# Attention scores as four 32-row tiles of 98 columns, the two images at partitions 0 and 64

### Which function is being tuned?

```python
def _L0_conv_ref(x, qkv_w, qkv_b, proj_w, proj_b, bias_table):   # WS = 7, NH = 4
    B, H, W, C = x.shape
    hd, N = C // nh, ws * ws                                      # 16, 49
    xw = x.reshape(B, H // ws, ws, W // ws, ws, C).transpose(0, 1, 3, 2, 4, 5).reshape(-1, N, C)
    qkv = xw @ qkv_w + qkv_b
    qkv = qkv.reshape(-1, N, 3, nh, hd).transpose(2, 0, 3, 1, 4)
    q, k, v = (qkv[0], qkv[1], qkv[2])
    attn = jnp.einsum('whqd,whkd->whqk', q, k) * hd ** (-0.5)
    attn = jax.nn.softmax(attn + rel_bias[None], axis=-1)
    out = jnp.einsum('whqk,whkd->whqd', attn, v)
    out = out.transpose(0, 2, 1, 3).reshape(-1, N, C) @ proj_w + proj_b
...
x = x + _L0_conv_ref(_gn(x), ...)
x = x + _L1_conv_ref(_gn(x), ...)      # 3x3 convolution, then a 1x1
```

### Which lines change?

Before, a window's scores of both images and all heads were one matmul: the queries of both images, laid out block-diagonally over 128 rows and 98 columns (`q_diag`), against keys copied once per head with the other heads' channels set to zero (4 x 49 columns). Now four matmuls take 32 rows each, one image and a pair of heads: 49 query columns against keys copied once per place in the pair (2 x 49 columns). The pair of heads chooses the PSUM bank, the image the partitions 0 to 48 or 64 to 112. So everything from the scores to the transposes has 113 partitions in place of 98. The scores are signalled and taken by halves of four windows in place of groups of two; ScalarE writes three tensors for the queries and keys in place of six.

```diff
+QP = C + TOK
...
-        k_bias = sb("k_bias", [128, NH])
+        k_bias = sb("k_bias", [128, 2])
...
-        rel_raw = sb("rel_raw", [2 * TOK, TOK, NH])
-        rel_bias = sb("rel_bias", [2 * TOK, 2, SC])
+        rel_raw = sb("rel_raw", [QP, TOK, NH])
+        rel_bias = sb("rel_bias", [QP, SC])
...
-                link(v.tensor_scalar(k_bias[:], head_mask[:], vec[:, BK:BK + 1], None, ALU.mult))
+                link(v.tensor_tensor(place_mask[:], head_mask[:, 0:2], head_mask[:, 2:4], ALU.add))
+                link(v.tensor_scalar(k_bias[:], place_mask[:], vec[:, BK:BK + 1], None, ALU.mult))
                 link(v.tensor_scalar(q_bias[:], vec[:, BQ:BQ + 1], float(HD) ** -0.5, None, ALU.mult))
-                for w in (0, 1):
-                    link(v.tensor_copy(rel_bias[:, w, :].rearrange("p (h k) -> p h k", h=NH),
-                                       rel_raw[:, ::-1, :].rearrange("p k h -> p h k")))
+                link(v.tensor_copy(rel_bias[:].rearrange("p (h k) -> p h k", h=NH),
+                                   rel_raw[:, ::-1, :].rearrange("p k h -> p h k")))
...
-            q_diag = sb("q_diag", [128, WPR, 2 * TOK], ctx=ph)
-            k_heads = sb("k_heads", [128, WPR, NH, TOK], ctx=ph)
+            q_all = sb("q_all", [128, WPR, TOK], ctx=ph)
+            k_heads = sb("k_heads", [128, WPR, 2, TOK], ctx=ph)
             v_heads = [sb(f"v_heads{i}", [2 * TOK, WPR, 128], ctx=ph) for i in (0, 1)]
-            prob = [sb(f"prob{i}", [2 * TOK, WPR, SC], ctx=ph) for i in (0, 1)]
+            prob = [sb(f"prob{i}", [QP, WPR, SC], ctx=ph) for i in (0, 1)]
             prob_t = sb("prob_t", [2 * TOK, WPR, 2, 2 * TOK], ctx=ph)
-            top = [sb(f"top{i}", [2 * TOK, WPR * NH], ctx=ph) for i in (0, 1)]
-            total = [sb(f"total{i}", [2 * TOK, WPR * NH], ctx=ph) for i in (0, 1)]
-            inv = [sb(f"inv{i}", [2 * TOK, WPR * NH], ctx=ph) for i in (0, 1)]
+            top = [sb(f"top{i}", [QP, WPR * NH], ctx=ph) for i in (0, 1)]
+            total = [sb(f"total{i}", [QP, WPR * NH], ctx=ph) for i in (0, 1)]
+            inv = [sb(f"inv{i}", [QP, WPR * NH], ctx=ph) for i in (0, 1)]
             att = sb("att", [128, ROWPOS], ctx=ph)
             in_parts = sb("in_parts", [128, NCH, 6], ctx=ph)
             norm1 = sb("norm1", [128, 2], ctx=ph)
...
-            S0, TAKEN0 = 4, 2
+            S0, TAKEN0 = 2, 2
...
                 def qk(R):
 
                     act.wait_ge(qk_done, 2 * R + 2)
-                    act.wait_ge(s_done, 4 * R + S0)
-                    for half in (0, 1):
-                        p = slice(C * half, C * half + C)
-                        act.activation(q_diag[p, :, TOK * half:TOK * half + TOK],
-                                       qkv_bank[0][p, 0:ROWPOS].rearrange("p (w n) -> p w n", n=TOK), ACT.Identity,
-                                       bias=q_bias[p, :], scale=float(HD) ** -0.5)
-                    for h in range(NH):
-                        ins = act.activation(k_heads[:, :, h, :],
+                    act.wait_ge(s_done, 2 * R + S0)
+                    act.activation(q_all[:], qkv_bank[0][:, 0:ROWPOS].rearrange("p (w n) -> p w n", n=TOK), ACT.Identity,
+                                   bias=q_bias[:], scale=float(HD) ** -0.5)
+                    for place in (0, 1):
+                        ins = act.activation(k_heads[:, :, place, :],
                                              qkv_bank[1][:, 0:ROWPOS].rearrange("p (w n) -> p w n", n=TOK), ACT.Identity,
-                                             bias=k_bias[:, h:h + 1], scale=head_mask[:, h:h + 1])
+                                             bias=k_bias[:, place:place + 1], scale=place_mask[:, place:place + 1])
                     ins.then_inc(qk_ready, 1)
...
                     for g in range(4):
                         act.wait_ge(t_done, 4 * R + g + 1)
-                        act.activation(prob_t[:, 2 * g:2 * g + 2, :, :].rearrange("p w e n -> p (w e n)"),
-                                       turn_bank[g % 2][0:2 * TOK, 0:2 * SC], ACT.Copy).then_inc(t_taken, 1)
+                        act.activation(prob_t[:, 2 * g:2 * g + 2, :, :].rearrange("p w e (i n) -> p (w e) i n", i=2),
+                                       turn_bank[g % 2][0:2 * TOK, :].rearrange("p (m i c) -> p m i c", m=4, i=2)[:, :, :, 0:TOK],
+                                       ACT.Copy).then_inc(t_taken, 1)
 
...
-                def scores(R, groups=range(4)):
+                def scores(R, half):
 
                     pe.wait_ge(qk_ready, R + 1)
-                    for g in groups:
-                        pe.wait_ge(s_taken, 4 * R + g + 1)
-                        for e in (0, 1):
-                            w = 2 * g + e
-                            ins = pe.matmul(score_bank[g % 2][0:2 * TOK, SC * e:SC * e + SC], q_diag[:, w, :],
-                                            k_heads[:, w, :, :].rearrange("p h k -> p (h k)"), start=True, stop=True)
-                        ins.then_inc(s_done, 1)
+                    pe.wait_ge(s_taken, 2 * R + half + 1)
+                    for e in range(HWIN):
+                        w = HWIN * half + e
+                        for n in range(4):
+                            image, hp = divmod(n, 2)
+                            p = slice(32 * n, 32 * n + 32)
+                            ins = pe.matmul(score_bank[hp][C * image:C * image + TOK, 2 * TOK * e:2 * TOK * e + 2 * TOK],
+                                            q_all[p, w, :], k_heads[p, w, :, :].rearrange("p h k -> p (h k)"),
+                                            start=True, stop=True)
+                    ins.then_inc(s_done, 1)
 
...
                         for e in (0, 1):
                             for hp in (0, 1):
                                 n = 2 * e + hp
-                                ins = pe.transpose(turn_bank[g % 2][0:2 * TOK, 2 * TOK * n:2 * TOK * n + 2 * TOK],
+                                ins = pe.transpose(turn_bank[g % 2][0:2 * TOK, 128 * n:128 * n + QP],
                                                    prob[b][:, 2 * g + e, 2 * TOK * hp:2 * TOK * hp + 2 * TOK],
-                                                   ident[0:2 * TOK, 0:2 * TOK])
+                                                   ident[0:QP, 0:QP])
                         ins.then_inc(t_done, 1)
 
...
                         if front:
-                            scores(R + 1, (0, 1))
+                            scores(R + 1, 0)
...
                         if front:
-                            scores(R + 1, (2, 3))
+                            scores(R + 1, 1)
...
                 def biased(R, b):
 
-                    for g in range(4):
-                        v.wait_ge(s_done, 4 * R + g + 1 + S0)
-                        v.tensor_tensor(prob[b][:, 2 * g:2 * g + 2, :],
-                                        score_bank[g % 2][0:2 * TOK, 0:2 * SC].rearrange("p (w c) -> p w c", w=2),
-                                        rel_bias[:], ALU.add).then_inc(s_taken, 1)
-                        if g % 2:
-                            h = g // 2
-                            v.wait_ge(s_taken, 4 * R + g + 1 + TAKEN0)
-                            v.tensor_reduce(top[b][:, HSC * h:HSC * h + HSC],
-                                            prob[b][:, HWIN * h:HWIN * h + HWIN, :].rearrange("p w (g k) -> p (w g) k", g=NH),
-                                            AX.X, ALU.max).then_inc(top_ready, 1)
+                    for h in (0, 1):
+                        v.wait_ge(s_done, 2 * R + h + 1 + S0)
+                        rows = prob[b][:, HWIN * h:HWIN * h + HWIN, :]
+                        for hp in (0, 1):
+                            cols = slice(2 * TOK * hp, 2 * TOK * hp + 2 * TOK)
+                            ins = v.tensor_tensor(rows[:, :, cols],
+                                                  score_bank[hp][0:QP, 0:2 * SC].rearrange("p (w c) -> p w c", w=HWIN),
+                                                  rel_bias[:, cols].unsqueeze(1).broadcast_to([QP, HWIN, 2 * TOK]), ALU.add)
+                        ins.then_inc(s_taken, 1)
+                        v.wait_ge(s_taken, 2 * R + h + 2)
+                        v.tensor_reduce(top[b][:, HSC * h:HSC * h + HSC],
+                                        rows.rearrange("p w (g k) -> p (w g) k", g=NH), AX.X, ALU.max)\
+                         .then_inc(top_ready, 1)
 
...
-                v.memset(q_diag[:], 0.0)
+                for scores in score_bank:
+                    v.memset(scores, 0.0)
```

More of the change, by code:

```diff
@@ L86, in build @@
         head_mask = sb("head_mask", [128, NH])
+        place_mask = sb("place_mask", [128, 2])
         v_mask = sb("v_mask", [2 * TOK, 2 * NH * HD])
@@ L190, in build @@
                                   [[NH, WS], [(2 * WS - 1) * NH, WS], [NH, WS], [1, NH]])
-                    p = TOK * half + WS * iq
+                    p = C * half + WS * iq
```

(10 more changed lines are left out.)

### What does the profiler show before the change?

How to read it: one execution, slowest core, us unless ns; L and a number is a source line. 1 busy time by engine, 2 the same in 40 slices (tenths; PEclk the granted TensorE clock), 3 DMA queues, 4 the chain that set the end, 5 groups by cost and what they waited for, 6 DMA issues and landing times. The chain is left out here.

```text
span 4917.3 us, 86610 instructions
## 1 busy us (share of the span) xinstructions
PE 4263.6 (87%) x27527; PEld 2757.0 (56%) x27527; DVE 3573.2 (73%) x7088; ACT 2186.0 (44%) x4451; POOL 2526.2 (51%) x1687
## 2 busy tenths in 40 slices
PE   2698988889989988898699999996999988888883
PEld 2577777777777777787344444443444434444431
DVE  4677777777777777775455555552899988988893
ACT  1444444444444444442122222223676766666661
POOL 1344444444444444442233343331788888888887
PEclk9999999999999999999899999997999999999996
DMA  6501111112111111111444444444454543544522
GB/s 116 110 16 42 31 44 44 43 44 44 36 22 43 31 44 44 43 31 30 112 121 118 122 122 121 118 121 70 69 71 58 91 63 58 97 58 58 97 32 43
DMA packets 629377, 328.81 MB, mean 67 GB/s; under 512 B 575516, under 2 KB 597020, under 8 KB 622860
## 3 DMA queue, kind: packets, MB, share of 16 engines
q1 hardware_dynamic: 516108, 298.49, 26.4%
q0 software_dynamic: 112896, 25.74, 6.0%
HBM read 185.52 MB, written 131.91 MB: 65 GB/s over the span
## 5 line engine op out<-in xcount | busy, mean ns | idle before, releaser
L1666 POOL DMA_INDIRECT y_out<-code_rows_d,code x768 | 1187.2, 1546 | 347.0 <-issue 211.8
L1111 PE MATMUL psum<-lev,mats 112*112 112x448 f32 (+1 forms) x2304 | 932.3, 561 | 33.8 <-DMA lev<-ctx_d 33.5
L519 POOL TENSOR_TENSOR prob<-prob,top 98x784 f32<-98x784 f32 x256 | 385.1, 1504 | 696.9 <-DVE top L813 696.9
L1111 PEld LDWEIGHTS psum<-lev,mats 112*112 112x112 f32 x2304 | 397.5, 175 | 521.1 <-issue 521.1
L527 POOL TENSOR_TENSOR prob<-prob,inv 98x784 f32<-98x784 f32 x256 | 382.0, 1514 | 350.2 <-DVE inv L834 350.2
L1756 DVE MAX8 best<-psum 128x8 f32<-128x512 f32 x784 | 501.0, 679 | 61.5 <-PE psum L1470 46.6
L1760 DVE FIND_INDEX8 code<-best,psum 128x8 uint32<-128x512 f32 x784 | 530.9, 688 | 0.0
L582 ACT ACTIVATE prob_t<-psum 98x392 f32<-98x392 f32 x512 | 227.4, 494 | 644.4 <-PE psum L666 644.4
L1467 PE MATMUL psum<-codes,x_s 64*128 64x512 f32 x1536 | 455.8, 670 | 59.3 <-DVE code L1760 34.3
L644 PE MATMUL psum<-k_heads,q_diag 128*98 128x196 f32 x2048 | 399.7, 339 | 104.8 <-ACT k_heads L568 52.2
L702 PE MATMUL psum<-x_hi,w_conv_hi 128*128 128x448 f32 x1008 | 418.8, 415 | 67.7 <-POOL x_lo L509 62.3
(11 more groups left out here) (200 smaller groups left out, 8349.3 us busy)
## 6 DMA issues: line engine op xcount, KB each, us to landing
ctx_d<-ctx_t SPq DMA_DIRECT2D x16, 1904.0 KB, 14.6
gated_d<-total SPq DMA_DIRECT2D x64, 420.0 KB, 3.0
x_in<-in_x SPq DMA_DIRECT2D x16, 1568.0 KB, 7.5
resid_d<-x SPq DMA_DIRECT2D x16, 1568.0 KB, 5.8
g_in<-gated_d SPq DMA_DIRECT2D x64, 392.0 KB
x_in<-resid_d SPq DMA_DIRECT2D x16, 1568.0 KB
out<-y_out SPq DMA_DIRECT2D x16, 1536.0 KB
bands_d<-in_taps SPq DMA_DIRECT2D x56, 378.0 KB, 6.6
```

The source lines that it names most:

```text
L519: pool.tensor_tensor(rows[h], rows[h], top[b][:, cols[h]].unsqueeze(2).broadcast_to([2 * TOK, HSC, TOK]), ALU.subtract).then_inc(less_top, 1)
L1111: ins = pe.matmul(bank[NB * l + h][0:RPW, 0:IH * n_out], mats[l][b][:, o, :], lev[l][b][:, half(h), j:j + n_out], start=o == 0, stop=o == ...
L1666: pool.indirect_dma_start(out=y_out[:, o, m, j, :], out_offset=None, in_=code_rows_d[:, :], in_offset=bass.IndirectOffsetOnAxis(ap=code[:, ...
```

### How long did it take before?

| what | value |
|---|---|
| median of 3 runs | 4919.61 us |
| the profiled execution's own time | 4919.1 us |
| its span in the profile | 4917.3 us |
| TensorE busy over the span | 4263.6 us (87%) |
| VectorE | 3573.2 us (73%) |
| GpSimd | 2526.2 us (51%) |
| ScalarE | 2186.0 us (44%) |
| attention and convolution stage, stretch 1000 to 1800 us: TensorE busy | 713.15 us |
| VectorE busy there | 630.42 us |
| ScalarE, GpSimd busy there | 362.87 us, 337.61 us |
| granted TensorE clock there | 0.96 |

### Did it help?

The edit saved 1.1% of the run time.

The changed kernel takes 4865.02 us (median of 4 runs, 4855.36 to 4868.9) against 4918.82 us before: a ratio of 0.9889 with a 95% interval of 0.987 to 0.9909, so it is 54 us, 1.1%, faster, and within 2%. The time forecast was 4858 us; it will be seen that this agreement hides steps that missed in both directions. One of the four launches of the kernel before ran in a slower state (5194.76 us), and the ratio leaves it out. The timelines come from one profiled execution of each kernel, 4917.3 us before and 4866.3 us after.

The account below looks back on a forecast made before the run. The prediction took TensorE as nearly always busy, with VectorE's chain to the next tokens ending almost together with it; row savings of 3.9 us a pair, 62 us over 16, gave 4858 us, between 4780 and 4945.

Parts of the forecast that it names:

- The four tiles run together, a round of 98 columns takes 99 ns: Attention scores on TensorE: if the new tiles run four together, a row has 16 rounds of about 99 ns.
- the rivals in which tiles wait for each other: Score tiles don't overlap: 6.3 us a row, 5380 us in all; only two images' overlap: about 4975 us; slower: 0.13.
- The scores save 1.4 us a row: Both score blocks of a window row on TensorE: 1.6 us in place of 3.0 us.
- 1.15 us had been forecast: TensorE's saving in a window row after 0.25 us more for transposes; kept whole only in the two-chunk row.
- In most rows TensorE will then wait for VectorE's tokens, so five rows keep only 0.4 us: Ahead of the next row's projection, TensorE waits for xw; five rows a pair save 0.4 us of 1.15 us.
- VectorE would gain little ahead of the tokens: VectorE's chain to xw: adds and reduces keep their sizes; it gains only the 0.46 us wait for second scores.
- ScalarE's three dropped activations are off the path: ScalarE drops three activations in each window row, off the path; no time was counted for them.
- No row gets slower: Per pair, rows save 0.4 us (five), 1.15 us (two chunks), 0.8 us (no convolution) or nothing (the eighth).
- the sum: Savings of a pair's eight window rows: 3.9 us a pair, 62 us over 16 pairs.

### Why the prediction came out near, and where its steps missed

The forecast was 4858 us and the kernel took 4865 us, 1.1% faster than before. The main cause is twofold. About half of the 54 us, 28 to 32 us, comes from ScalarE, which writes queries and keys with three activations a window row for six: with three idle activations put back into the changed kernel it took 4893.15 us, and with three left out of the kernel before, 4888.45 us for 4920.90. This half lies in the start and the first two image pairs. The other half, 23 to 27 us, is TensorE's, in the steady pairs: four score tiles run side by side, so a block of four windows holds its queue 0.82 us for 1.32 us, less what the wider transposes, the coarser release and falls of the clock take. (Window rows are numbered 0 to 7 in an image pair; rows 1, 2, 3, 5, 6 carry one convolution chunk of the pair before, row 4 two.)

- *The four tiles run together, a round of 98 columns takes 99 ns.* Right: 102 ns. Nothing in the traces supported the rivals in which tiles wait for each other. The Trainium skill ("TensorE: Matmul & The Clock Gate", "Measured speedup vs the span model") gives 3.07 times for four tiles of 32 rows and 512 columns. The trace agrees in kind, with its 26 ns from one tile instruction to the next; no run here measures one such tile alone, so the factor isn't shown.
- *The scores save 1.4 us a row.* Missed in size: 1.0 us. The prediction took the busy time of a block, 1.49 us, as its cost; from its start to that of the next work it was 1.32 us. The transposes cost 0.28 us as against 0.25 us forecast (0.82 for 0.68 us, twice), and the output projection between them 0.08 us. The first scores to the value matmuls took 4.69 us and take 4.05 us, 0.64 us less, where 1.15 us had been forecast. Behind them the value matmuls hold the queue 2.00 us for 1.84 us and the convolution some 0.1 us more, which no run explains. So 0.39 and 0.36 us are left in rows 4 and 6, in which TensorE waited for nothing before or after; for row 4, with its two chunks, 1.15 us had been forecast.
- *In most rows TensorE will then wait for VectorE's tokens, so five rows keep only 0.4 us.* This is the step that failed as a mechanism. The waits for the tokens summed to 20.9 us for 22.1 us in 800 us, and the short ones in rows 2 and 3 (0.25 and 0.36 us) went away. That VectorE would gain little ahead of the tokens was nearly right: in rows 2 and 5 its copies of them start 0.37 us sooner after the first scores. But the two copies then took 0.87 us where they had taken 1.46 to 1.59 us beside a GpSimd subtraction. So the tokens came 1.0 to 1.1 us sooner and 0.3 us before TensorE, and rows 2 and 5, which VectorE had held up before, gained the most, 0.92 and 0.78 us. With 0.70 us of matmuls added a row, rows 2, 4, 5 and 6 grew by 0.67 to 0.69 us. Had the copies stayed long, row 2 would by these numbers have kept about 0.4 us, as forecast (an estimate: tokens at 8.64 us, TensorE at 8.25).
- *ScalarE's three dropped activations are off the path.* Wrong in the first image pair, and about half of the result. The prediction read only the steady stretch. In the first pair no convolution stands between the key projection and the scores, TensorE waited 3.68 us a row for the keys and waits 1.82 us now. The pair fell from 119.8 to 102.2 us. In steady pairs the step held: with the dropped activations alone, on the kernel before, they stayed at 138.5 us.
- *No row gets slower.* Implied by the sum, and wrong. Row 3 grew by 0.67 us and row 1 by 0.92 us. In row 3 the second scores now wait for both adds of the first half, 1.85 us for 1.16 us, after which TensorE's granted clock fell in ten of twelve steady pairs (1.00 to 0.90 over the row). Where it fell the row took 17.5 us, in the two pairs where it didn't 16.04 us, against 16.60 us before: the fall costs 1.5 us in a pair that gained 2.1 us in all, and no term held it. The coarser release alone, put into the kernel before, made it 10 us slower, without such a fall in row 3. Rows 0 and 1 together gained nothing (35.1 to 35.3 us): what row 0 saves is waited for in row 1, where the convolution needs a subtraction of GpSimd's that comes 3.7 us late in both kernels. With the dropped activations alone it was the same, 0.9 us shorter and 1.05 us longer.

So 62 us were forecast from steady pairs, 3.9 us each, and they gave 2.1 us each. The first two pairs gave 24 us where the sum had 8. Too large a term and a missing one cancelled: that the time came out near was luck.

### What carries over to other kernels?

Take the cost of a pipelined matmul block from its start to the start of what follows it, not from its busy time. Before an engine is called off the path, look at the iterations at the edges, where the work that usually fills its latency is missing: one pair in sixteen held a third of this gain. When an engine is made faster, check whether the chain you expect it to run into starts from that same engine, and whether its last link overlaps other work that will shift against it: here that link changed by more than the engine's own saving. When an engine's output is released in larger portions, charge that to the rows where the consumer is late, and look at TensorE's granted clock there.

### What did the runs show of the hardware that was not expected?

VectorE's copies of the tokens and GpSimd's subtraction seem for the most part to exclude each other. In the kernel before (first fence) and in the changed one (second fence) the two start 0.1 us apart in the same order, yet once VectorE is the longer one and once GpSimd:

```profile
988.34 1.08 POOL L509 TENSOR_TENSOR x_lo<-x_n,x_hi 128x448 fp32r<-128x448 f32 x1
988.45 1.59 DVE L799 TENSOR_SCALAR xw<-x_in,norm 128x392 f32 x2
```

```profile
952.58 1.91 POOL L512 TENSOR_TENSOR x_lo<-x_n,x_hi 128x448 fp32r<-128x448 f32 x1
952.68 0.87 DVE L804 TENSOR_SCALAR xw<-x_in,norm 128x392 f32 x2
```

Where no subtraction runs beside them the copies take 0.87 us, and a subtraction of this size takes 1.07 us where no copy does, so one of the two pays some 0.7 to 0.8 us. It is this turn that gave the token copies of rows 2, 4 and 5 their 0.6 to 0.7 us. The Trainium skill ("SBUF — State Buffer", "SBUF: two separate sides") describes a port pair for which VectorE's two-port modes and GpSimd contend, held by one of them for a whole instruction. The lengths fit that roughly. By the same section the one that starts first gets it; by the starts in these two pairs of lines that would have been GpSimd both times. The first pair agrees, the second doesn't, and the measurement decides against it as far as a profiled start tells the start of the claim. Why the turn changed stays open; no run here moved one of the two against the other alone.

The granted clock went with small changes of a wait. Row 3 kept 1.00 with waits of 1.16 us before, of 1.50 us with more score matmuls and of 1.64 to 1.66 us with the coarser release alone; in the changed kernel, with waits of 1.83 to 1.87 us, it fell to 0.90 in ten of twelve steady pairs and stayed in two. So the wait's length alone doesn't decide it. And more instructions in TensorE's loop have a price beyond their own time: with 16 more to a score block TensorE paused a second time, for 1.5 to 2.1 us, at the head of each later pass of the loop. What the pause is no run shows.
